# Cross-attention and routed experts on one core: attention regrouped into slots of two heads, and the expert scatters moved into the output tensor

### What does this kernel compute?

```python
q, k, v = layernorm(x) @ Wq, context @ Wk, context @ Wv            # 8 heads of 64
attn = softmax(q k^T * 64**-0.5)                                    # 112 x 375 for each head
x = x + (attn @ v) @ Wout + bout
n = layernorm(x)
logits = n @ Wr / 16                                                # 8 experts, the best 2 by logits + rb
w = softmax of the two chosen logits
x = x + sum_e w[e] * ((n @ W1[e]) * silu(n @ W3[e])) @ W2[e]        # routed
      + ((n @ Ws1) * silu(n @ Ws3)) @ Ws2                           # shared
```

### Which lines change?

Attention runs in 8 slots of two heads for each pair. A slot on TensorE is: scores of two heads, two or three units, the sums of the heads of two slots ago, then six transposes of the probabilities of the slot before, then the context or x transposes of that slot, if any. One maximum instruction covers both heads over two adjacent PSUM banks, likewise one reciprocal, one GpSimd multiply, and one high and one low part of the transposed probabilities; the exponentials stay one for each head. The transposed context has two buffers instead of one, and the units are dealt anew over the slots. The high part of the expert weights that are split in the background moves from GpSimd to ScalarE. In the expert part the shared result is stored to the output tensor itself, the scatters add there, with a bounds check that drops the padding rows, and the final copy is gone.

```diff
 UNIT_BANKS = 3
-PROLOGUE = ["c0", "c1", "k0", "k1", "k2", "k3", "v0", "xt0", "xt1", "v1", "q0", "v2"]
-EVEN = [([], ["c0", "c1"]), ([], ["q1", "k0"]), ([], ["k2"]), ([], ["k1", "v0"]),
-        ([], ["wout"]), ([], ["v2", "xt0"]), ([], ["xt1"]), ([], ["v1", "k3"])]
-ODD = [([], ["c0", "c1"]), ([], []), ([], ["k0"]), (["v1"], []),
-       ([], ["v0", "k3"]), ([], ["q0"]), ([], ["v2", "k2"]), (["wout"], ["k1"])]
-
-
-def slots_of(p, odd, last):
-
-    full = ODD if odd else EVEN
-    drop = set()
-    if not odd and isinstance(p, int) and p == 0:
-        drop.add("wout")
-    if last and odd:
-        return [([], []), ([], ["t0"]), ([], ["t1"]), ([], []), ([], ["wout"]), ([], []), ([], []), ([], [])]
+PROLOGUE = ["c00", "c10", "k00", "k10", "k20", "k30", "v00", "xt0", "xt1", "v10", "q0", "c01", "c11"]
+UNITS = [["v20", "q1"], ["k01", "k11", "k21"], ["v01", "w1"], ["v11", "k31"],
+         ["v21", "k00", "k10"], ["q0", "k20"], ["v00", "k30"], ["v10", "w0"]]
+TURNS = [[], [], ["c00", "c10"], ["xt0", "xt1"], [], [], ["c01", "c11"], []]
+NEXT = {"k00", "k10", "k20", "k30", "v00", "v10", "q0", "xt0", "xt1", "c00", "c10", "c01", "c11"}
...
-        bank = [top.enter_context(nc.psum_tensor(f"bank{i}", [128, 512], F32)) for i in range(8)]
+        banks = [top.enter_context(nc.psum_tensor(f"banks{i}", [128, 2, 512], F32)) for i in range(4)]
+        bank = [banks[i // 2][:, i % 2, :] for i in range(8)]
...
-        cT_hi, cT_lo = sb("cT_hi", [128, ME], F32R), sb("cT_lo", [128, ME], F32R)
-        cT_tail = sb("cT_tail", [128, ME], F32R)
+        cT_hi = [sb(f"cT_hi{i}", [128, ME], F32R) for i in range(2)]
+        cT_lo = [sb(f"cT_lo{i}", [128, ME], F32R) for i in range(2)]
+        cT_tail = [sb(f"cT_tail{i}", [128, ME], F32R) for i in range(2)]
...
-        S_BANK, PT_BANK, O_BANK, U_BANK = bank[0:2], bank[2:4], bank[4], bank[5:8]
+        S_BANKS, PT_BANKS, O_BANK, U_BANK = banks[0], banks[1], bank[4], bank[5:8]
...
-                pool.wait_ge(half_in, 48 * (h + 1))
-                pool.tensor_tensor(hi, raw, one[:].to_broadcast([128, 512]), ALU.mult).then_inc(half_hi, 1)
                 pool.wait_ge(half_hi, 3 * h + m + 1)
                 pool.tensor_tensor(raw.bitcast(F32R), raw, hi.bitcast(F32), ALU.subtract).then_inc(half_lo, 1)
...
-                for s in range(16):
-                    pool.wait_ge(inv_ready, 16 * p + s + 1)
-                    pool.tensor_tensor(probs[:, s % 4, :], probs[:, s % 4, :],
-                                       inv_sum[:, s:s + 1].to_broadcast([N, M]), ALU.mult).then_inc(probs_ready, 1)
-                    odd = bool(s // 8)
-                    early, late = slots_of(p, odd, last)[s % 8]
-                    for name in early + late:
+                for s in range(8):
+                    two = slice(2 * (s % 2), 2 * (s % 2) + 2)
+                    pool.wait_ge(inv_ready, 8 * p + s + 1)
+                    pool.tensor_tensor(probs[:, two, :], probs[:, two, :],
+                                       inv_sum[:, 2 * s:2 * s + 2].rearrange("p (e o) -> p e o", o=1).to_broadcast([N, 2, M]),
+                                       ALU.mult).then_inc(probs_ready, 1)
+                    for name in slot_units(p, last, s):
...
+            def hi_of_piece(h, m):
+
+                act.wait_ge(half_in, 48 * (h + 1))
+                act.activation(stage[:, m * 512:(m + 1) * 512].bitcast(F32R), stage[:, 1536 + m * 512:2048 + m * 512],
+                               ACT.Copy).then_inc(half_hi, 1)
+
...
+            def slot(p, last, s):
+
+                g2 = 8 * p + s
                 first = isinstance(p, int) and p == 0
-                if lead:
-                    act.wait_ge(max_ready, gh + 1)
-                    wait(act, pT_made, gh - 3)
-                    act.activation(probs[:, s % 4, :], S_BANK[s % 2][0:N, 0:M], ACT.Exp, bias=neg_max[:, s:s + 1],
-                                   accum_out=row_sum[:, s:s + 1]).then_inc(exp_ready, 1)
-                early, late = slots_of(p, bool(odd), last)[s % 8] if lead else ([], [])
-
-                def run(names):
-                    for name in names:
-                        if name != "wout":
-                            unit(unit_count(p, bool(odd), last, name), name, 1 - odd,
-                                 U_BANK[bank_of(p, bool(odd), last, name)], *v_count(p, bool(odd), last, name))
-
-                run(early)
-                if not (first and s < 2) and s < 18:
-                    t = s - 2
-                    act.wait_ge(pT_made, gh - 1)
-                    wait(act, o_made, 8 * p + t // 2 - 1)
-                    act.activation(pT_hi[:, (t // 2) % 2, :, t % 2, :],
-                                   PT_BANK[t % 2][0:KR, 0:KT * N].rearrange("p (t n) -> p t n", t=KT),
+                if not (first and s < 2) and s < 10:
+                    act.wait_ge(pT_made, g2 - 1)
+                    wait(act, o_made, g2 - 3)
+                    act.activation(pT_hi[:, s % 2, :, :, :],
+                                   PT_BANKS[0:KR, :, 0:KT * N].rearrange("p e (t n) -> p t e n", t=KT),
                                    ACT.Copy).then_inc(pT_hi_ready, 1)
-                run(late)
-                if s % 2 == 0 and not (first and s < 4):
-                    o_part(8 * p + s // 2 - 2, (s // 2 - 2) % 8)
+                if s == 0 and not first:
+                    run(p - 1, False, slot_turns(p - 1, False, 7))
+                elif 0 < s <= 8:
+                    run(p, last, slot_turns(p, last, s - 1))
+                if s < 8:
+                    act.wait_ge(max_ready, g2 + 1)
+                    for e in range(2):
+                        h = 2 * s + e
+                        exp = act.activation(probs[:, h % 4, :], S_BANKS[0:N, e, 0:M], ACT.Exp, bias=neg_max[:, h:h + 1],
+                                             accum_out=row_sum[:, h:h + 1])
+                    exp.then_inc(exp_ready, 1)
+                    run(p, last, slot_units(p, last, s))
+                    for h, m in pieces_of(p, last, s):
+                        hi_of_piece(h, m)
+                if not (first and s < 2) and s < 10:
+                    o_part(g2 - 2, (s - 2) % 8)
...
+            def slot(p, last, s):
+
+                g2 = 8 * p + s
                 first = isinstance(p, int) and p == 0
-                if lead and s % 2 == 0:
-                    dve.wait_ge(scores_made, 8 * p + s // 2 + 1)
-                    for n in range(2):
-                        dve.tensor_reduce(neg_max[:, s + n:s + n + 1], S_BANK[n][0:N, 0:M], AX.X, ALU.max,
-                                          negate=True).then_inc(max_ready, 1)
-
+                if s < 8:
+                    dve.wait_ge(scores_made, g2 + 1)
+                    dve.tensor_reduce(neg_max[:, 2 * s:2 * s + 2], S_BANKS[0:N, :, 0:M], AX.X, ALU.max,
+                                      negate=True).then_inc(max_ready, 1)
+                if not (first and s < 2) and s < 10:
+                    dve.wait_ge(pT_hi_ready, g2 - 1)
+                    dve.tensor_tensor(pT_lo[:, s % 2, :, :, :],
+                                      PT_BANKS[0:KR, :, 0:KT * N].rearrange("p e (t n) -> p t e n", t=KT),
+                                      pT_hi[:, s % 2, :, :, :].bitcast(F32), ALU.subtract).then_inc(pT_ready, 1)
...
+                if s < 8:
+                    dve.wait_ge(exp_ready, g2 + 1)
+                    dve.reciprocal(inv_sum[:, 2 * s:2 * s + 2], row_sum[:, 2 * s:2 * s + 2]).then_inc(inv_ready, 1)
+                    for name in slot_units(p, last, s):
+                        run(p, last, name)
...
+            def scores(p, last, s):
+
+                i, m = s // 4, s % 4
+                if s == 0:
+                    pe.wait_ge(unit_done, made_before(p, "q0"))
+                if s == 2:
+                    pe.wait_ge(unit_done, done_count(p, last, "q1"))
+                pe.wait_ge(unit_done, done_count(p, last, f"k{m}1") if i else made_before(p, f"k{m}0"))
+                wait(pe, exp_ready, 8 * p + s)
+                for n, (q, k) in enumerate(((q_hi, k_hi), (q_lo, k_hi), (q_hi, k_lo))):
+                    for half in range(2):
+                        rows = slice(64 * half, 64 * half + 64)
+                        mm = pe.matmul(S_BANKS[0:N, half, 0:ME], q[rows, m, i, :], k[i][rows, m, :],
+                                       start=(n == 0), stop=(n == 2))
+                mm.then_inc(scores_made, 1)
+
+            def sums(p, s):
+
+                a, j = 8 * p + s - 2, (s - 2) % 8
+                i, m = j // 4, j % 4
+                pe.wait_ge(pT_ready, a + 1)
+                if m == 0:
+
+                    pe.wait_ge(v_ready, KT * (2 * p + i + 1))
+                wait(pe, o_ready, a)
+                vh, vl, cols = v_hi[i], v_lo[i], slice(m * 128, (m + 1) * 128)
+                pt = [t[:, j % 2, :, :, :].rearrange("p t e n -> p t (e n)") for t in (pT_hi, pT_lo)]
+                product(O_BANK[:, 0:N2],
```

(215 more changed lines are left out.)

189 lines of the change are left out of this document (60 added, 129 removed).

### What does the profiler show before the change?

The page is one execution under the profiler, slowest core; times in us unless marked ns, Lnnn a source line. Parts: engine busy times, 40 slices in busy tenths (PEclk is TensorE's granted clock), DMA queues, the critical chain, the costliest instruction groups (busy, mean ns, idle before and its releaser), DMA issues. The chain is left out here.

```text
span 1242.3 us, 27587 instructions
## 1 busy us (share of the span) xinstructions
PE 1156.3 (93%) x7710; PEld 1010.2 (81%) x7710; DVE 747.1 (60%) x2149; ACT 670.6 (54%) x1743; POOL 761.8 (61%) x805
## 2 busy tenths in 40 slices
PE   5889999999999999999999769998899999999993
PEld 4778888888888888888888658787788888888883
DVE  4667777787778777777777736565643333343331
ACT  4667776677777677667767443323133443433431
POOL 4779878977897788789878734655303333333332
PEclk9899999999999999999999888989999999999997
DMA  4203232223213232323233257212247336333854
GB/s 131 84 25 110 63 111 82 90 86 111 83 52 123 80 105 61 116 77 103 72 103 101 84 170 272 85 58 90 94 138 189 58 55 161 55 57 61 263 147 136
DMA packets 103761, 128.61 MB, mean 104 GB/s; under 512 B 18816, under 2 KB 71888, under 8 KB 103632
## 3 DMA queue, kind: packets, MB, share of 16 engines
q1 hardware_dynamic: 82864, 102.93, 25.8%
q0 software_dynamic: 11760, 16.06, 7.3%
q10 hardware_dynamic: 9072, 8.78, 2.4%
HBM read 77.81 MB, written 53.61 MB: 106 GB/s over the span
## 5 line engine op out<-in xcount | busy, mean ns | idle before, releaser
L513 POOL TENSOR_TENSOR probs<-probs,inv_sum 112x375 f32<-112x375 f32 x256 | 208.3, 815 | 91.2 <-DVE inv_sum L742 91.2
L600 ACT ACTIVATE probs<-bank,neg_max 112x375 f32<-112x375 f32 x256 | 147.0, 574 | 124.6 <-DVE neg_max L730 121.4
L1459 DVE TENSOR_TENSOR hT_lo<-bank,hT_hi 128x512 fp32r<-128x512 f32 x91 | 62.9, 691 | 226.6 <-ACT hT_hi L1229 214.2
L1192 POOL DMA_INDIRECT z_scratch<-stage,to_row x48 | 74.9, 1561 | 187.1 <-ACT stage L1237 142.9
L730 DVE TENSOR_REDUCE neg_max<-bank 112x1 f32<-112x375 f32 x256 | 127.6, 540 | 32.9 <-PE bank L878 32.5
L757 DVE TENSOR_TENSOR pT_lo<-bank,pT_hi 125x336 fp32r<-125x336 f32 x256 | 129.5, 506 | 28.3 <-ACT pT_hi L615 22.1
L907 PE MATMUL bank<-ident,probs 112*125 112x112 f32 x768 | 138.4, 290 | 7.0 <-POOL probs L513 7.0
L907 PEld LDWEIGHTS bank<-ident,probs 112*125 112x125 f32 x768 | 106.8, 190 | 41.7 <-issue 24.8
L1223 ACT ACTIVATE stage<-bank 128x512 f32<-128x512 f32 x91 | 54.4, 597 | 148.9 <-PE bank L1528 126.5
L479 POOL TENSOR_TENSOR v_lo<-v_raw,v_hi 125x512 fp32r<-125x512 f32 x96 | 123.3, 1284 | 7.5
L615 ACT ACTIVATE pT_hi<-bank 125x336 fp32r<-125x336 f32 x256 | 113.2, 442 | 14.4 <-PE bank L907 14.4
(11 more groups left out here) (267 smaller groups left out, 3344.1 us busy)
## 6 DMA issues: line engine op xcount, KB each, us to landing
w_split_scratch<-stage SPq DMA_DIRECT2D x16, 1536.0 KB, 6.1
ring<-w_split_scratch SPq DMA_DIRECT2D x16, 1536.0 KB
stage<-in_L_ffn_W SPq DMA_DIRECT2D x48, 256.0 KB, 3.1
ctx_in<-in_ctx SPq DMA_DIRECT2D x32, 281.2 KB
xg<-x_sorted_scratch ACTq DMA_DIRECT2D x63, 136.0 KB
x_in<-in_x SPq DMA_DIRECT2D x16, 224.0 KB, 3.6
x_res<-in_x SPq DMA_DIRECT2D x32, 112.0 KB, 2.9
x_scratch<-x SPq DMA_DIRECT2D x32, 112.0 KB, 1.9
```

The costliest lines, as they stand in the source:

```text
L513: pool.tensor_tensor(probs[:, s % 4, :], probs[:, s % 4, :], inv_sum[:, s:s + 1].to_broadcast([N, M]), ALU.mult).then_inc(probs_ready, 1)
L600: act.activation(probs[:, s % 4, :], S_BANK[s % 2][0:N, 0:M], ACT.Exp, bias=neg_max[:, s:s + 1], accum_out=row_sum[:, s:s + 1]).then_inc(e ...
```

### What were the times without the change?

| what | value |
| --- | --- |
| time before, median of 3 runs | 1245.66 us (1244.47 to 1247.93) |
| the profiled execution, its time and its span | 1243.99 us, span 1242.3 us |
| TensorE matmul busy in the span | 1156.3 us (93%) |
| VectorE, ScalarE, GpSimd busy | 747.1, 670.6, 761.8 us |
| the stretch from 148 to 676 us (attention): TensorE, VectorE, ScalarE, GpSimd busy | 515.53, 395.01, 372.36, 441.43 of 528 us |
| the stretch from 676 to 760 us (end of attention, first expert steps): TensorE busy | 64.90 of 84 us |
| the stretch from 1228 to 1240 us: all compute engines busy | 0 us |

### What was predicted before the run?

TensorE was taken to bound the attention, issuing almost without a break. Savings 23 + 6 + 8 - 9 + 13.4 = 41 us gave 1204 us, between 1182 and 1228 us, with chance 0.92 of faster and 0.05 of slower.

### What happened to the run time?

The edit cost 2.6% of the run time.

The changed kernel takes 1276.14 us (median of 8 runs, 1274.22 to 1279.78) where the kernel before takes 1244.43 us beside it: a ratio of 1.0258, 95% interval 1.0241 to 1.0274. It is slower by 32 us; 41 us of gain had been forecast.

What follows compares the result with a forecast made beforehand.

Steps and rivals of the forecast that it cites:

- I charge 0.07 us a slot: Attention slots: the joint maximum ends later and the low part of six transposes stands just ahead of the sums; 9 us lost.
- strongest way to the other side: Attention: chain from scores to sums no longer fits behind two units; TensorE waits 0.6 us in 128 slots, 77 us, 1272 us.
- One entry and exit of a transpose group less in each slot: Attention on TensorE: six transposes in one run save 0.18 us in 128 slots, 23 us; context and x groups 6 us.
- The scores' wait for the exponentials: Attention: scores wait some 16 us for the exponentials; the looser order should give back half, 8 us.
- The copy at the end: End of the kernel: the final copy, 13.4 us with nothing else running, goes away completely.
- The dropped padding rows: Expert part's scatters: dropping the padding rows was said to cost nothing on the path.

### Why was the prediction wrong?

It said 1204 us, between 1182 and 1228 us; the kernel took 1276.14 us against 1244.43 us.

**The main cause.** In three of eight slots of a pair TensorE stands about a microsecond because a unit needs the PSUM bank of a context or x transpose that VectorE has not yet finished reading. Two transposes in one slot take two of the three shared banks; VectorE works off their low parts only behind the next slot's joint maximum (0.94 us) and joint low part (0.86 us); TensorE reaches that bank with its second unit. With one of the three collisions removed by moving one transpose to the slot before, and nothing else changed, the kernel took 1256.7 us; with two removed 1232.9 us; with all three removed 1223.6 us, and then the trace records no wait of TensorE in the steady loop. In the changed kernel these three waits are 2.90 us of a pair of 45.50 us. The last of these three runs also moved two units between slots, so the 9 us of its step are less cleanly the third wait's than the 19 and 24 us are of the first two. The regrouping itself is no loss: the old attention with the new expert part took 1232.9 us, 9 us more than the regrouped attention without the collisions.

VectorE could not help itself: the low part of a context had its input at 316.68 us and began at 318.66 us, with two whole instructions of its program ahead of it. The Trainium skill says in "TensorE: Matmul & The Clock Gate", section "Architectural detail: the array is 16× 32×32, not 1× 128×128", that VectorE and ScalarE take their queue in strict order, where TensorE's queue can pull weight loads ahead; for VectorE the trace agrees, with this delay of 1.98 us.

Step by step:

- *"I charge 0.07 us a slot" for new waits.* This is the step that failed most. The recorded waits are 3.12 us in a pair of eight slots, 0.39 us a slot, more than five times the charge. And they are not where the prediction, and its strongest way to the other side, looked: the sums wait 0.22 us in a pair, the units 2.90 us. That way (0.6 us at each slot's sums, 1272 us) came near the measured time by luck: the sums wait 0.03 us a slot. The prediction followed the data from scores to sums and did not follow the three banks round the new order.
- *One entry and exit of a transpose group less in each slot, 0.18 us, and 0.1 us for each context or x group: 29 us.* This failed too. In a pair, transposes held TensorE 6.93 us before and 7.58 us after, and products 34.57 and 34.80 us, waits taken off: the bare stream became 0.88 us longer (0.55 us in the run without any wait), where 1.84 us less were forecast. Cutting the run of six into three ahead of the sums and three behind them gave 1277.8 us, no change, where 1298 us would have followed from the forecast's price. The price came from reading 0.25 us for three transposes behind a product against 0.42 us behind the scores as the cost of one more group, by what stands ahead of it. What stands behind it counts as well: behind the sums three held TensorE 0.25 us ahead of a product and 0.41 us ahead of the scores. In the new order every run of transposes ends at the scores. So six take not twice 0.25 us but 0.65 us ahead of other transposes and 0.74 us ahead of the scores, and six of the context, 0.56 us ahead of the sums before, now take 0.74 us. An entry behind the scores does cost something (0.35 us for three ahead of a product), but what its removal saved was spent again at the other end.
- *The scores' wait for the exponentials, half of 16 us.* The wait, 1.04 us in a pair, went away whole. Right in direction, and in size twice what was said.
- *The copy at the end, 13.4 us.* With the expert part alone the kernel took 1232.9 us, 10.3 us less than before. What the forecast left out is the last scatter's landing and the end of the program, which remain: 4.7 us from the last scatter's issue to the end.
- *The dropped padding rows cost nothing on the path.* Right: the scatter's issue takes 1561 ns of GpSimd in both kernels, and the scatters alone made the kernel faster.
- *One maximum, or two?* Undone alone, it moved nothing: 1275.6 us.

In one pair: 1.04 us of old wait away, 3.12 us of new ones, 0.88 us of longer stream, 2.96 us in all; by 14 steady pairs 41 us, less about 10 us at the end.

Whether the runs of transposes are bound by their weight loads was not tried. In a stretch where six transposes hold TensorE 0.74 us, the trace shows their six loads of 125 fp32 columns starting 0.11 us apart, each recorded as 0.19 us and overlapping the next, 0.73 us from the first start to the last end. The Trainium skill ("TensorE: Matmul & The Clock Gate", section "LDWEIGHTS (loading the stationary operand)") gives a load's time in ns as its columns divided by 1.2, whatever the rows; by that page's figure 125 columns would be an estimate of 104 ns, near the 0.11 us between the starts in the trace.

### What carries over to other kernels?

When work is dealt out anew over slots that share PSUM banks in turn, write the sequence of bank users down and ask of each, not who reads its data, but which engine last reads the bank and what that engine does first by program order: two short users in a row can stall the second user behind them in every round, though it reads other data. A price for switching read from one row's distance to the next is not a saving until the joined run has been priced in its new place, with what then stands ahead of it and behind it. And a joint instruction of the same elements is worth only what overlapping single ones leave open, 0.06 us for the maximum here.

### What did the runs show of the hardware that was not expected?

- Two maxima of 375 columns, recorded at 543 ns each, take 1.00 us in succession, against 0.94 us for one of 750 columns over two adjacent banks.
- How long transposes of fp32 probabilities (112 x 125) hold TensorE depends on what follows: behind the sums, three hold it 0.25 us ahead of a product, 0.32 us ahead of other transposes and 0.41 us ahead of the scores; six hold it 0.65 us ahead of other transposes and 0.74 us ahead of the scores. The granted clock was 1.00 (2.4 GHz) in all these stretches.
- GpSimd's multiply of two heads in one instruction takes 1438 ns, against two of 815 ns.
